# FFN weight quantised over 71 slots, last value pieces four slots back, output groups behind the last scores

## The diff under test

- The 44 quantising steps of the FFN weight were in seven of eight slots from 3 on, to slot 52. Now they are in nine of sixteen slots (every slot from 62 on), 3 to 73. The four transposes of the weight move from slots 62, 64, 65, 67 to 78, 80, 82, 83.
- The four Y pieces move from slots 114, 116, 118, 120 to 118, 119, 120, 121.
- Of batch 1's output groups, number 0 stays at slot 122; number 1 moves from slot 126 to behind the last slot.
- Of batch 0's last projection, the matmul of group 1 moves from between the last `mix_tile` and `cross(1, 3)` to behind `cross(1, 3)`.
- `mix` of the last three quarters but one gets waits on `rows_1`, the copies of batch 1's finished groups out of PSUM (quarter 29 on the first, 30 on the second).

```diff
--- before.py
+++ after.py
@@ -65,7 +65,7 @@
             plan[slot_of(u, 3, 0)] = ("K", 1, u + 1)
             plan[slot_of(u, 3, 2)] = ("V", 3, u + 1)
 
-    for t, g in enumerate((114, 116, 118, 120)):
+    for t, g in enumerate((118, 119, 120, 121)):
         plan[g] = ("Y", t, UNITS - 1)
     return plan
 
@@ -86,9 +86,10 @@
 
 
 QUANT_STEPS = 11
-QUANT_SLOTS = [g for g in range(3, ALL_SLOTS) if g % 8 != 5][:QUANT_STEPS * C]
-
-WEIGHT_TURN = (62, 64, 65, 67)
+QUANT_IN = (0, 1, 2, 3, 4, 5, 7, 9, 15)
+QUANT_SLOTS = [g for g in range(3, 74) if g % SLOTS in QUANT_IN or g > 61][:QUANT_STEPS * C]
+
+WEIGHT_TURN = (78, 80, 82, 83)
 QUANT_AT = {g: divmod(n, QUANT_STEPS) for n, g in enumerate(QUANT_SLOTS)}
 
 FIRST_QUANT = 5
@@ -115,7 +116,7 @@
 FFN_FIRST = 9
 
 ROWS_1 = (120, 124)
-CROSS_1 = (122, 126)
+CROSS_1 = (122,)
 QUERIES_MOVE, OUT_WEIGHT_LOAD = range(9, 9 + 3 * Q_COPIES, 3), 50
 
 TAIL_SIGNALS = (
@@ -840,6 +841,8 @@
 
             def mix(q):
                 pe.wait_ge(scaled, q + 1)
+                if q > QUARTERS - C:
+                    pe.wait_ge(done["rows_1"], q - (QUARTERS - C))
                 for t in range(UT):
                     ins = mix_tile(q, t)
                 ins.then_inc(mixed, 1)
@@ -1062,16 +1065,16 @@
 
             last = QUARTERS - 1
             pe.wait_ge(done["w_turned"], C)
-            cross(1, range(C - 2, C - 1))
+            cross(1, range(1, 2))
+            cross(1, range(2, 3))
             for t in range(UT):
                 if t == UT - 1:
                     self_proj(0, range(0, 1))
                 pe.wait_ge(last_scaled, t + 1)
                 ins = mix_tile(last, t)
             ins.then_inc(mixed, 1)
-            self_proj(0, range(1, 2))
             cross(1, range(C - 1, C))
-            self_proj(0, range(C // 2, C))
+            self_proj(0, range(1, C))
 
             norm_T(1)
             keep_clock(1, proj[1], xt_filler)
```

## The program it belongs to

```python
scores = jnp.einsum('bhqd,bhkd->bhqk', q, k) / math.sqrt(D)     # 16 heads of 32
attn = jax.nn.softmax(scores, axis=2)                           # over the queries
...
x = x + _L0_xattn_ref(_layernorm(x, axis=-1), ctx_1024, ...)    # cross-attention
x = x + _L0_attn_ref(_layernorm(x, axis=-1), ...)               # 4 local heads, 12 linear ones
x = x + _L0_ffn_ref(_layernorm(x, axis=-1), weight, bias)
...
# FFN: rows and weight rounded to FP6 in blocks of 32
xq, xs = _mx_quantize(x2)
wq, ws = _mx_quantize(w2)
xd = (xq * xs[..., None]).reshape(x2.shape)
wd = (wq * ws[..., None]).reshape(w2.shape)
out = xd @ wd.T + bias
```

## Where the time went without the edit

| | |
|---|---|
| median of 3 runs | 346.88 us (346.13 to 347.44) |
| profiled execution | 346.69 us, its span 345.0 us |
| TensorE (PE) busy | 333.9 us, 97% |
| VectorE (DVE) busy | 256.7 us, 74% |
| ScalarE (ACT) busy | 250.6 us, 73% |
| GpSimd (POOL) busy | 50.9 us, 15% |
| share of the chain that ended last | PE 89%, DVE 5%, ACT 4% |

### Profiler output for the unedited kernel

How to read it: one execution, slowest core, us unless ns; L and a number is a source line. 1 busy time by engine, 2 the same in 40 slices (tenths; PEclk the granted TensorE clock), 3 DMA queues, 4 the chain that set the end, 5 groups by cost and what they waited for, 6 DMA issues and landing times.

```text
span 345.0 us, 7433 instructions
## 1 busy us (share of the span) xinstructions
PE 333.9 (97%) x2580; PEld 266.2 (77%) x2580; DVE 256.7 (74%) x452; ACT 250.6 (73%) x1164; POOL 50.9 (15%) x61
## 2 busy tenths in 40 slices
PE   7989899999999999999999999999999999889996
PEld 7878678888888888888887788688788888636555
DVE  2898879985998699869876784478655755647993
ACT  3456299887889688879887598687899898935300
POOL 8003011111111111111111021111111111202000
DMA  7998931396439644993496549473634344840001
GB/s 255 293 273 207 206 79 38 96 202 147 101 88 201 150 98 104 196 269 93 105 202 205 162 128 219 101 275 78 210 96 101 91 102 112 251 175 1 2 0 61
DMA packets 43287, 49.78 MB, mean 144 GB/s; under 512 B 5097, under 2 KB 24817, under 8 KB 43121
## 3 DMA queue, kind: packets, MB, share of 16 engines
q1 hardware_dynamic: 43232, 49.30, 56.3%
q10 hardware_dynamic: 16, 0.00, 0.0%
HBM read 23.60 MB, written 0.52 MB: 70 GB/s over the span
## 4 chain that ended last, share of the span: by engine, by line
PE 89%; DVE 5%; ACT 4%; issue 1%; POOL 0%; POOLq 0%
PE score L829 14%; PE att L836 9%; PE proj L758 8%; PE proj L760 8%; PE proj L759 8%; PE proj L768 8%; PE proj L770 8%; PE proj L769 8%; ACT ex L689 2%; PE score L803 2%; PE score L776 2%; PE att L776 1%; DVE q0S L1224 1%; PE proj L993 1%; PE score L1011 1%
## 5 line engine op out<-in xcount | busy, mean ns | idle before, releaser
L689 ACT ACTIVATE ex<-score,negmax 128x128 f32<-128x128 f32 x512 | 181.4, 392 | 42.6 <-DVE negmax L1384 42.0
L689 ACT ACTIVATION_READ_ACCUMULATOR ex<-score,negmax 128x1 f32 x512 | 117.8, 230 | 0.0
L1384 DVE TENSOR_REDUCE negmax<-score 128x4 f32<-128x512 f32 x128 | 86.1, 680 | 30.1 <-PE score L829 30.1
L491 POOL TENSOR_TENSOR vn<-v,rsums 128x512 f32<-128x512 f32 x31 | 33.9, 1094 | 221.6 <-DVE rsums L1392 221.6
L768 PE MATMUL proj<-wkv_hi,ctxT_hi 128*128 128x512 f32 (+1 forms) x144 | 53.5, 371 | 1.5 <-DVE v L1192 1.5
L770 PE MATMUL proj<-wkv_hi,ctxT_lo 128*128 128x512 f32 (+1 forms) x144 | 53.2, 369 | 0.0
L769 PE MATMUL proj<-wkv_lo,ctxT_hi 128*128 128x512 f32 (+1 forms) x144 | 53.1, 369 | 0.0
L760 PE MATMUL proj<-ctxT_hi,wkv_lo 128*128 128x512 f32 x120 | 47.5, 396 | 0.0
L758 PE MATMUL proj<-ctxT_hi,wkv_hi 128*128 128x512 f32 x120 | 47.5, 396 | 0.0
L759 PE MATMUL proj<-ctxT_lo,wkv_hi 128*128 128x512 f32 x120 | 47.5, 396 | 0.0
L829 PE MATMUL score<-q1S,kS 128*128 128x256 f32 x192 | 35.3, 303 | 0.0
(11 more groups left out here) (255 smaller groups left out, 423.4 us busy)
## 6 DMA issues: line engine op xcount, KB each, us to landing
kS<-k_hi SPq DMA_DIRECT2D x120, 64.0 KB, 2.1
kS<-k_hi SPq DMA_DIRECT2D x60, 128.0 KB, 2.4
kS<-k_lo SPq DMA_DIRECT2D x58, 128.0 KB, 2.3
raw<-in_ctx SPq DMA_DIRECT2D x28, 256.0 KB, 5.0
raw<-in_ctx SPq DMA_DIRECT2D x1, 1024.0 KB, 5.0
ex<-in_L_xattn_Wkv SPq DMA_DIRECT2D x2, 512.0 KB, 7.2
v<-in_L_xattn_Wq SPq DMA_DIRECT2D x1, 1024.0 KB, 10.2
ex<-in_L_xattn_Wkv SPq DMA_DIRECT2D x1, 1024.0 KB, 11.9
```

The lines of the kernel that those rows point to most:

```text
L491: nc.gpsimd.tensor_tensor(vn[:, q % 2].rearrange("p t (j d) -> p t j d", j=HG), v[:, u % 2, :, m * P:(m + 1) * P].rearrange("p t (j d) -> ...
L689: ins = nc.scalar.activation(ex[:, q % 2, t, j], score[t][:, j * TQ:(j + 1) * TQ], ACT.Exp, bias=negmax[:, t, j:j + 1], accum_out=sums[:, ...
L1384: nc.vector.tensor_reduce(negmax[:, t], score[t][:].rearrange("p (j q) -> p j q", j=HG), AX.X, ALU.max, negate=True).then_inc(maxed, 1)
```

## Forecast, written ahead of the run

TensorE was taken to bound most of the loop, with ScalarE starved for 1.24 us near its end. Terms 0 - 1.2 - 0.55 + 0.25 = -1.5 us gave 345.4 us, range 343.8 to 347.2 us.

## On the chip

Run time stayed within half a per cent, up by 0.44%.

The changed kernel takes 348.58 us (median of ten runs), the kernel before 346.96 us on the same chips: ratio 1.0044, 95% interval 1.0025 to 1.0062. The forecast was 345.4 us. Nine of the ten executions of the kernel before lie between 345.96 and 347.44 us, one took 351.85 us; those of the changed kernel lie between 347.60 and 350.67 us. The profiled execution took 349.14 us, its span is 347.4 us.

What follows compares the result with a forecast made beforehand.

Steps and rivals of the forecast that it cites:

- spreading the weight's quantising steps and transposes: Main loop, early slots lightened, slots 62 to 83 loaded: only VectorE's slack pays or gains, counted as 0.
- the order behind the last scores: Behind the last scores: projection group 1 of batch 0 no longer holds cross(1, 3) back, 0.55 us saved.
- The 0.25 us that were to be given back: Ahead of the transposes: the moved projection matmul costs some 0.9 us more TensorE work, about 0.25 us of it showing.
- 1.2 us from moving the Y pieces: Loop's end: scores 115 to 120 up to 2.8 us earlier, ScalarE fills idle time; 1.2 us gained after some loss.
- The way in which the forecast said that it could be slower: Crowded Y pieces with cross(1, 0) starve ScalarE in slots 119 to 123, transposes delay maxima: 348.8 us; slower, chance 0.10.

## Review

### Why the prediction was wrong

**What was right.** The forecast was 1.5 us faster; the kernel became 1.6 us slower. That spreading the weight's quantising steps and transposes pays nothing was right. VectorE's maxima came up to 3.9 us earlier in slots 20 to 60 (slot 45's at 129.46 us in place of 133.34) and that of slot 79 came 0.7 us later (204.97 in place of 204.26), while TensorE's scores stood 0.91 us ahead at slot 0, 0.91 at slot 60 and 0.86 at slot 112. TensorE bounds that stretch and ran through it in the same time:

```profile
160.00:180.00 20.00, 20.00 (x156) 16.59 (x155) 15.26 (x29) 17.00 (x86) 3.67 (x4) 1.00 0.61 141
180.00:200.00 20.00, 20.00 (x149) 15.28 (x148) 17.42 (x29) 13.34 (x65) 2.88 (x3) 1.00 0.60 185
200.00:220.00 20.00, 20.00 (x162) 15.94 (x161) 14.53 (x23) 16.55 (x80) 3.45 (x5) 1.00 0.64 140
```

(windows of the changed kernel around slots 60 to 86; the second figure is TensorE's busy time, the fourth VectorE's.)

**Right in direction, its size too small: the order behind the last scores.** The forecast was 0.55 us saved and 0.25 us given back, 0.3 us net. From the start of slot 127's exponentials to the transposes behind the norm it was 7.49 us before and 6.88 us after, so 0.6 us net, and with the Y pieces back in their old slots 7.00 us, 0.5 us net. The 0.25 us that were to be given back did not show: the last matmul of batch 0's projection ends at 312.89 us, just as VectorE delivers the normalised rows at 312.93 us.

**The step that failed: 1.2 us from moving the Y pieces.** It said that with two pieces gone from slots 114 and 116 the scores of slots 115 to 120 come up to 2.8 us earlier and ScalarE fills its idle time. The scores of slots 118 and 119 did start 2.8 us earlier, counted from slot 112. But key piece 3, at slot 117, also came 2.8 us earlier, and its results leave their bank (the part of PSUM that its matmuls wrote) through a chain that did not move. ScalarE copies out a rounded high part in its turn behind the exponentials, and VectorE writes the rest, the low part, into the buffer from which key piece 2's low part is still being copied. Those copies came late themselves: that part was ready at 281.98 us, but SyncE issued six copies of the high part first (3.73 us), and the low part's landed at 287.97 us. The Y pieces at 114 and 116 had filled that time. Without them TensorE reached the Y piece of slot 119, which needs the very bank, at 287.05 us, and waited 1.82 us until 288.87 us. The forecast put this wait at nothing. The drain (copying out) of the first Y piece and the maximum of slot 119 stood behind it on VectorE and came late as well.

**This wait on an undrained bank is the main cause of the loss, and it is shown.** With only the Y piece of slot 119 given another bank the kernel took 345.56 us in place of 348.58, with no wait of TensorE there (ratios to the kernel before 0.9947 and 1.0044). With only the Y pieces put back in their old slots it took 346.25 us. With nothing but the Y pieces moved, the kernel before went to 349.8 us. Two conditions hold the drain, one below the other. With the copies' wait taken away and the bank kept, the kernel took 347.67 us and TensorE still waited 1.28 us, now for ScalarE's high part.

The sum of the loss, counted from slot 112 in the profiled execution: 1.82 us of wait, 1.81 us of half clock (the Y piece 2.68 us in place of 1.40, the value sums behind it 1.54 us in place of 1.01), 0.34 us from slot 120 to 124 (0.21 of it is a pause between the scores and output group 0, which now comes one slot behind the last Y piece and needs it drained); less 0.6 us behind the last scores. That is 3.4 us, less 0.9 us of head start before the loop 2.5 us; the spans differ by 2.4 us. Eight of the ten executions of the changed kernel had a mean clock of 0.999 or more. If they had the same wait and no head start, which only a profile could show, the sum for them is 1.82 + 0.34 - 0.6 = 1.6 us; their median is 348.4 us, 1.4 us above the kernel before.

**The same step also had the wrong bound.** In the traces nothing is gained by it even without the wait. TensorE has the same pieces to do up to slot 124 in either order, and in the kernel before two chains already met there: the scores of slot 124 started at 297.52 us and their maximum was ready at 298.87 us, while ScalarE became free at 298.95 us. ScalarE's 1.24 idle us between 288 and 294 us were real, and with the bank freed the exponentials of slot 121 did start 1.2 us earlier than before (17.03 us behind slot 112's scores in place of 18.22). But ScalarE then waited 1.01 us for slot 123, behind the four Y pieces, a value sum and an output group, and that slot started 0.1 us later than before. Its last slot started 26.76 us behind slot 112's scores, against 26.47 us before: 1.2 us was forecast, -0.3 us measured. The time of that kernel does not show this loss: it is 1.6 us below the kernel before on its chip, 0.6 us of it behind the last scores and 0.97 us, in the profiled execution, a head start at slot 0. Whether its other executions had that head start is open. The idle time of an engine in a window isn't a gain until the other engine's work up to the next meeting point has become less.

The way in which the forecast said that it could be slower gave 348.8 us, close to the measured time by luck, as it went by another road: it had ScalarE starved by the crowded Y pieces and said nothing of the bank.

The Trainium skill says in "Perfetto Trace Analysis", section "Optimizing Tensor Performance", that independent matmul groups should rotate through different PSUM banks so that the emptying of one overlaps the matmuls of the next. This case agrees, and shows where two banks fell short here: from the end of key piece 3 (about 284.8 us) to its bank being free it took 4.1 us, while in between stood only a Y piece of 1.40 us and two slots' scores, 2.3 us together.

### What to carry to other kernels

When filler work is moved out from between two producers that share a bank or a staging buffer, first add up how long the earlier one's way out takes (copy on one engine, subtraction on the next, the transfers that stand before it in the issuing queue, landing) and compare it with what is left in between. When one wait is taken away, look for the next condition of the same instruction: here it lay 0.5 us behind the first. And where TensorE is full up to some slot, changing the order of its pieces gains only what the engine behind it lacks at that slot, not what it lacks on average before it.

### What the runs showed of the hardware

**A short wait can cost a fall of the clock as well.** TensorE stood still from 287.05 to 288.87 us in the profiled execution, and its granted clock fell from 2.4 to 1.2 GHz at 289.2 us, when it was at work again, and rose again at 292.6 us. That cost 1.8 us, as much as the wait itself. It fell in two of ten executions of the changed kernel and in two of four of the kernel with the Y pieces alone moved (mean clock 0.995). Of the two kernels with a wait of 1.28 us it fell in none of the ten executions of one and in one of the four of the other, whose profiled execution was not that one and in which two waits of 0.8 us follow. In the 21 executions of the three kernels with no wait there the mean clock was 0.999 or more. So the fall was seen only in kernels with that wait; how long a wait it takes is not shown. The Trainium skill ("TensorE: Matmul & The Clock Gate", part 1) says that a monitor sets the gate by how busy the array has been recently, passing half or all of the pulses of 2.4 GHz. The two levels in the trace agree with that.

**The loop's start moves by up to 1.9 us between profiled executions.** Slot 0's scores started at 38.45 to 40.34 us in eight kernels that are alike up to there. Part of it is a meeting of two engines. In the kernel before, GpSimd's bias additions ran beside VectorE's low parts of the queries (columns: start us, us):

```profile
30.76 2.99 POOL L482 TENSOR_TENSOR xt<-xt,bias_rows 128x512 f32<-128x512 f32 x2 [12.62 <-DMA bias_rows<-in_L_ffn_bias]
...
31.06 4.68 DVE L1224 TENSOR_TENSOR q0S<-outT,q_hi 32x512 fp32r<-32x512 f32 x4 [1.03 <-ACT q_hi L599]
```

and in the changed kernel, where the bias rows had landed earlier:

```profile
29.59 2.55 POOL L483 TENSOR_TENSOR xt<-xt,bias_rows 128x512 f32<-128x512 f32 x2 [11.45 <-DMA bias_rows<-in_L_ffn_bias]
...
31.06 3.77 DVE L1227 TENSOR_TENSOR q0S<-outT,q_hi 32x512 fp32r<-32x512 f32 x4 [1.55 <-ACT q_hi L600]
```

The four subtractions start at the same time and take 0.9 us longer, which is the 0.91 us at slot 0; the additions take 0.4 us longer. Singly, a subtraction takes 0.69 us when no addition runs. Before, the first two ended at 32.60 and 34.30 us, each 0.55 us behind the end of an addition (32.05 and 33.75), and took 1.54 and 1.67 us; in the changed kernel only the first was held so (32.68 us, the addition's end at 32.13). In the other profiled kernels the same holds: with the additions starting at 30.76 us or later the four took 4.68 to 4.92 us, with a start at 30.06 us or earlier 3.56 to 3.97 us. The Trainium skill ("SBUF — State Buffer", terms) says that VectorE and GpSimd arbitrate for a shared port pair, that one of them holds it for a whole instruction, and that the other blocks. The trace agrees: a subtraction that met a running addition ended a fixed 0.55 us behind it, and the second addition, 1.73 us in place of 1.29, was held in its turn.
